# Attention in groups of two batches, residual rows kept on chip, one weight tile rounded per batch

**Trace summary.** How to read it: one execution, slowest core, us unless ns; L and a number is a source line. 1 busy time by engine, 2 the same in 40 slices (tenths; PEclk the granted TensorE clock), 3 DMA queues, 4 the chain that set the end, 5 groups by cost and what they waited for, 6 DMA issues and landing times. The chain is left out here.

```text
span 2246.0 us, 34744 instructions
## 1 busy us (share of the span) xinstructions
PE 1926.8 (86%) x12227; PEld 1110.2 (49%) x12303; DVE 1467.6 (65%) x2539; ACT 574.6 (26%) x1085; POOL 814.1 (36%) x665
## 2 busy tenths in 40 slices
PE   3527988989788855798988999599999999999998
PEld 1214555455566733565655667344444444444443
DVE  1076577652578855677876776377777777777774
ACT  0121231221466632232323323111111111111110
POOL 0154424430232333564644544033333333333332
PEclk8757999999899987999999999799999999999999
DMA  9572412211788853987979885233333233332322
GB/s 308 185 251 96 141 52 103 88 49 35 246 259 269 273 168 105 216 145 160 196 159 199 142 177 137 84 85 71 70 65 75 61 70 70 70 65 61 70 63 50
DMA packets 367985, 291.31 MB, mean 130 GB/s; under 512 B 250054, under 2 KB 278726, under 8 KB 367632
## 3 DMA queue, kind: packets, MB, share of 16 engines
q1 hardware_dynamic: 357744, 268.51, 47.3%
q0 software_dynamic: 10144, 21.53, 3.8%
HBM read 170.87 MB, written 66.90 MB: 106 GB/s over the span
## 5 line engine op out<-in xcount | busy, mean ns | idle before, releaser
L2211 PE MATMUL bank<-gateT,xqT 128*128 128x512 bf16 x1150 | 268.7, 383 | 25.9 <-DMA xqT<-mxb 21.0
L2211 PE MATMUL bank<-upT,xqT 128*128 128x512 bf16 x1200 | 275.7, 379 | 0.0
L2225 PE MATMUL bank<-downT,mhT 128*128 128x512 bf16 x1200 | 269.6, 382 | 6.6 <-DMA mhT<-hb 6.6
L2092 POOL TENSOR_TENSOR hq<-hr,hscale 128x1024 f32<-128x1024 f32 x50 | 95.6, 1912 | 292.8 <-DVE hr L2173 292.8
L2211 PEld LDWEIGHTS bank<-gateT,xqT 128*128 128x128 bf16 x1200 | 118.1, 99 | 167.9 <-DMA xqT<-mxb 21.1
L2225 PEld LDWEIGHTS bank<-downT,mhT 128*128 128x128 bf16 x1200 | 118.0, 98 | 150.4 <-DMA mhT<-hb 7.1
L2211 PEld LDWEIGHTS bank<-upT,xqT 128*128 128x128 bf16 x1200 | 117.6, 98 | 142.1 <-issue 1.0
L1856 PE MATMUL bank<-xgT,wT 128*128 128x400 bf16 x768 | 148.5, 359 | 35.3 <-DVE qT L1748 34.0
L2163 DVE TENSOR_TENSOR hraw<-mact,bank 128x512 f32<-128x512 f32 x100 | 68.3, 683 | 129.8 <-ACT mact L2126 129.8
L2126 ACT ACTIVATE mact<-bank 128x512 f32<-128x512 f32 x100 | 59.2, 592 | 325.5 <-PE bank L2211 325.5
L1279 PE MATMUL bank<-xsT,gu 128*128 128x256 bf16 (+1 forms) x1152 | 130.1, 275 | 0.9 <-DVE xsT L1203 0.8
(11 more groups left out here) (254 smaller groups left out, 3501.3 us busy)
## 6 DMA issues: line engine op xcount, KB each, us to landing
crow<-in_ctx SPq DMA_DIRECT2D x32, 512.0 KB
arow<-in_ctx SPq DMA_DIRECT2D x32, 512.0 KB
gu_raw<-in_L_ffn_w_gate SPq DMA_DIRECT2D x16, 704.0 KB
gu_raw<-in_L_ffn_w_up SPq DMA_DIRECT2D x16, 704.0 KB
slots_d<-zeros SPq DMA_DIRECT2D x4, 2048.0 KB
xs<-slots_d SPq DMA_DIRECT2D x16, 512.0 KB
down_raw<-in_L_ffn_w_down SPq DMA_DIRECT2D x16, 512.0 KB
eout_d<-eo SPq DMA_DIRECT2D x32, 256.0 KB, 2.1
```

The source lines that it names most:

```text
L2092: pool.tensor_tensor(blocks(hq[j][:, :]), blocks(hr[:, :]), wide(hscale[:, :], MXB), ALU.mult).then_inc(hdq_done, 1)
L2211: ins = pe.matmul(bank[2 * u + v][:, :], xqT[k][:, a, c, :], w[:, h, c, i0:i0 + D], start=n == 0, stop=n == 11)
L2225: ins = pe.matmul(bank[6 + k][:, :].rearrange("p (r q) -> p r q", r=4), hT[j][:, a, c, :], downT[:, h, 2 * j + c // 4:16:4, c % 4, :], sta ...
```

**Starting point.**

| what | value |
|---|---|
| median of 3 runs | 2226.33 us |
| profiled execution, its own time | 2248.14 us |
| span of the profiled execution | 2246.0 us |
| PE, DVE, ACT, POOL busy over the span | 86%, 65%, 26%, 36% |
| mean granted TensorE clock | 0.936 |
| attention, first gather to last output product | about 828 to 1428 us of the span |

**Computes.**

```python
x = x + tanh(g_ffn[0]) * moe(layernorm(x))     # top 2 of 16 experts: two gathered rows are added per token
# L1_xattn, for each of 32 batches: 100 rows of x, a cache ctx of 361 rows (both keys and values)
q, k_new, v_new = x @ wq.T, x @ wk.T, x @ wv.T
k, v = concat([ctx, k_new]), concat([ctx, v_new])       # 461 keys
out = softmax(q @ k.T * scale) @ v @ wo.T
x = x + tanh(g_xattn[1]) * out
# L1_ffn: gate_w and up_w (2048 x 512) are rounded to blocks of 32 in fp8, with one scale per block
```

**Patch.** Groups hold two batches. The gathered rows stay in a ring of eight SBUF buffers until they are added up, so x2 is no longer written and read. The projection uses four banks in turn. Tile b is rounded in the course of batches b - 2 to b, in parts on Vector, with three source buffers and two rounded ones; the order of loads and of GpSimd's work follows from this. All engines run through the batches one by one. Shortened:

```diff
-    NB = 4
+    NB = 2
     AHEAD = NB + 1
+    RING = 8
-        xin = [sb(f"xin{k}", [S, D]) for k in range(2)]
-        xres = [sb(f"xres{k}", [S, D]) for k in range(2)]
+        xrow = [sb(f"xrow{k}", [S, D]) for k in range(RING)]
+        pick = [sb(f"apick{n}", [S, 4], U32) for n in range(4)]
...
             def _(sp):
-                def send_x2(n, k):
-                    sp.wait_ge(x2_done, n + 1)
-                    sp.dma_start(x2_d[bass.ds(n * S, S), :], row_of(n, k)).then_inc(signal, 16)
+                def load_x(n):
+                    if n >= RING:
+                        sp.wait_ge(x3_out[n % 2], 16 * ((n - RING) // 2 + 1))
+                        apart(sp)
+                    sp.dma_start(row_of(n), xs_d[n * S:n * S + S, :]).then_inc(x_in[n % RING], 16)
...
-                        sp.dma_start(xres[k][:, :], x2_d[b * S:b * S + S, :]).then_inc(xres_in[k], 16)
...
+                for n in range(4):
+                    load_pick(n)
+                for n in range(3):
+                    load_x(n)
+                for n in range(2):
+                    load_tile(n)
+                load_ctx(0)
+                for n in range(3, 5):
+                    load_x(n)
+                load_tile(2)
+                load_ctx(1)
                 turn_keys(0)
+                load_ctx(2)
...
             def _(pool):
+                for n in range(2):
+                    fetch(n)
+                scale_tile(0)
                 values(0)
+                norm(0)
+                fetch(2)
+                norm(1)
+                fetch(3)
+                norm(2)
+
+                for b in range(B):
+                    if b >= 1:
+                        scale_tile(b)
+                    if b == 0:
+                        values(1)
+                    if b + 2 < B:
+                        values(b + 2)
+                    if b + AHEAD + 1 < B:
+                        fetch(b + AHEAD + 1)
+                    if b + AHEAD < B:
+                        norm(b + AHEAD)
...
             def _(dve):
+                for b in range(B):
+                    t, i, k = b // NB, b % NB, b % 2
+                    if b >= 1:
+                        attended_lo(b - 1)
+                    if b + 1 < B:
+                        tile_divided(b + 1)
+                    dve.wait_ge(s_ps, b + 1)
...
+                    new_values_lo(b)
+                    if b + NB < B:
+                        norm(b + NB)
+                    inverse(b)
+                    if b + 1 < B:
+                        tile_step(b + 1)
+                    dve.wait_ge(pT_hi, b + 1)
...
+                    if b + NB < B:
+                        rows_lo(b + NB)
+                    tile_lo(b)
+                    if b >= 1:
+                        add(b - 1)
+                    if i == NB - 1 and t + 1 < GR:
+                        project_lo(t + 1)
+                    if b + AHEAD < B:
+                        gathered(b + AHEAD)
+                        moments(b + AHEAD)
+                    if b + 1 < B:
+                        tile_rounded(b + 1)
+                    if b + 2 < B:
+                        tile_blocks(b + 2)
...
             def _(pe):
+                    if t >= 1:
+                        pe.wait_ge(w_lo, t * NB)
                     for q in range(8):
-                        if q >= 2 or later(t, 1):
-                            pe.wait_ge(qk_lo, t * 8 + q - 1)
-                        if q < 2 and later(t, 1):
-                            pe.wait_ge(w_lo, t * TILES - 1 + q)
+                        if q >= 4:
+                            pe.wait_ge(qk_lo, t * 8 + q - 3)
+                        if q == 3 and t >= 1:
+                            pe.wait_ge(pT_lo, t * NB)
...
-                                ins = pe.matmul(bank[4 + q % 2][:, 0:NB * S],
+                                ins = pe.matmul(bank[4 + q % 4][:, 0:NB * S],
```

More of the change, by code:

```diff
@@ L1349, in attention_phase @@
         stats, mv, rstd, power = sb("astats", [S, 2, 6]), sb("amv", [S, 2, 2]), sb("arstd", [S, 2]), sb("apower", [S, 1])
[L1350 to L1353, removed]
+        wsrc = [sb(f"awsrc{n}", [P, D]) for n in range(3)]
+        wq_ = [sb(f"awq{n}", [P, D]) for n in range(2)]
+        wscale = [sb(f"awscale{n}", [P, D // MXB]) for n in range(2)]
+        wamax, winv = sb("awamax", [P, D // MXB]), sb("awinv", [P, D // MXB])
+        crow_in, x3_out, got = ([sem(f"{n}{k}") for k in range(2)] for n in ("crow_in", "x3_out", "got"))
+        x_in, pick_in = [sem(f"ax_in{k}") for k in range(RING)], [sem(f"pick_in{n}") for n in range(4)]
+        w_in = [sem(f"aw_in{n}") for n in range(3)]
         first_done, x2_done = sem("first_done"), sem("x2_done")
@@ L1364, in attention_phase, with tile_of, row_of @@
         wo_ps, x3_done = sem("wo_ps"), sem("x3_done")
[L1365 to L1370, removed]
         w_round, w_left, w_dq, w_ps, w_hi, w_lo = (sem(f"aw_{n}") for n in (
             "round", "left", "dq", "ps", "hi", "lo"))
[L1374 to L1410, removed]
+        def tile_of(n):
+            return (gate2, g["gateT"], n // 2) if n % 2 == 0 else (up2, g["upT"], n // 2)
+        def row_of(n):
+            return xrow[n % RING][:, :]
         with nc.Block() as block:
@@ L1444, in load_ctx, with load_tile @@
+                def load_tile(n):
+                    src, _, at = tile_of(n)
+                    if n >= 3:
+                        sp.wait_ge(w_left, n - 2)
+                        apart(sp)
+                    sp.dma_start(wsrc[n % 3][:, :], src[at * P:at * P + P, :]).then_inc(w_in[n % 3], 16)
+                def load_ctx(b):
+                    k = b % 2
+                    sp.dma_start(crow[k][:, 0:2, :], ctx[b, 0:256, :].rearrange("(c p) d -> p c d", p=P)
                                  ).then_inc(crow_in[k], 16)
-                    sp.dma_start(crow[k][0:LAST, 2, :], row[256:CTX, :]).then_inc(crow_in[k], 16)
+                    sp.dma_start(crow[k][0:LAST, 2, :], ctx[b, 256:CTX, :]).then_inc(crow_in[k], 16)
@@ L1456, in turn_keys @@
                             V[b % 3][0:rows, r, :, :].rearrange("p h d -> p (h d)")).then_inc(kT_in[b % 2], 16)
[L1458 to L1462, removed]
-                for n in range(2):
[L1464 to L1469, removed]
@@ L1470, in _ @@
-                turn_keys(0)
[L1471 to L1500, removed]
-                        sp.dma_start(xres[k][:, :], x2_d[b * S:b * S + S, :]).then_inc(xres_in[k], 16)
[L1502 to L1513, removed]
@@ new lines, in _ @@
+                for n in range(2):
+                    load_tile(n)
[4 more added lines that the diff above has]
+                load_ctx(1)
+                turn_keys(0)
+                load_ctx(2)
+                for n in range(4, 6):
+                    load_pick(n)
+                for b in range(B):
+                    if b + 6 < B:
+                        load_pick(b + 6)
+                    if b + 5 < B:
+                        load_x(b + 5)
+                    if b + 3 < B:
+                        load_tile(b + 3)
+                    if b == 0:
+                        turn_keys(1)
+                        load_ctx(3)
+                    if b + 2 < B:
+                        turn_keys(b + 2)
+                    if b + 4 < B:
+                        load_ctx(b + 4)
+                    if b >= 1:
+                        send(b - 1)
@@ L1517, in _ @@
+                send(B - 1)
                 for k in range(2):
@@ L1522, in _, with norm @@
                 st = Steps(pool, pool_c)
-                pool.memset(V[0][:, 2, :, :], 0.0).then_inc(const_set, 1)
-                pool.memset(V[1][:, 2, :, :], 0.0).then_inc(const_set, 1)
-                pool.memset(V[2][:, 2, :, :], 0.0).then_inc(const_set, 1)
                 pool.memset(power[:, :], -0.5).then_inc(const_set, 1)
+                for k in range(3):
+                    pool.memset(V[k][:, 2, :, :], 0.0).then_inc(const_set, 1)
                 pool.memset(prob[:, KEYS:], 0.0).then_inc(const_set, 1)
                 pool.wait_ge(const_set, 5)
-                def norm(n, k):
+                def norm(n):
+                    k = n % 2
                     pool.wait_ge(stat_done, n + 1)
@@ L1559, in scale_tile @@
                     apart(pool)
-                    pool.tensor_tensor(blocks(wq_[n][:, :]), blocks(wq_[n][:, :]), wide(wscale[n][:, :], MXB),
+                    pool.tensor_tensor(blocks(q[:, :]), blocks(q[:, :]), wide(wscale[n % 2][:, :], MXB),
                                        ALU.mult).then_inc(w_dq, 1)
-                for n in range(NB):
-                    fetch(n, n % 2, (0, n))
                 for n in range(2):
-                    norm(n, n)
-                    fetch(n + NB, n, (1, n))
+                    fetch(n)
@@ L1567, in _ @@
+                scale_tile(0)
                 values(0)
-                for n in range(2, NB + 1):
-                    norm(n, n % 2)
```

(237 more changed lines are left out.)

185 lines of the change are left out of this document (62 added, 123 removed).

**Outcome.** The kernel now needs 1.2% more time.

| what | before | after |
|---|---|---|
| median of 4 runs | 2229.46 us | 2257.62 us |
| ratio | | 1.0121, 95% interval 1.0088 to 1.0154 |
| profiled execution, its own time | 2248.14 us | 2258.95 us |
| span of the profiled execution | 2246.0 us | 2257.0 us |
| mean granted TensorE clock | 0.936 | 0.938 |

What follows compares the result with a forecast made beforehand. TensorE was taken to pace the attention stage, with 57.6 us of idle time to win. 18 us off the loop plus 18 to 22 off the ramp took 2226 to about 2188 us, range 2162 to 2220.

Steps and rivals of the forecast that it cites:

- What should go: Attention stage: most projection stops for evictions, the round trip of x2 through DRAM and its late adds would go.
- The projection's gaps: TensorE's stops for evictions with two banks, 5.48 us in one group; mostly removed, about 35 us over seven boundaries.
- the waits for the add of x2: Late adds: TensorE waited 21.2 us ahead of the output product, Vector 34.7 us ahead of the add; to go.
- The lead to the first score: Ramp before the loop: two batches normalised and projected instead of four, 18 us less, 8 us of it moving into the loop.
- A product of 200 columns: Projection on TensorE: about 0.087 us each, set between 0.17 us for 400 columns and 0.045 us for 100.
- twice the number costs about 4 us: Projection on TensorE: doubling the number of products by halving their columns to 200 adds about 4 us in all.
- The step that failed: Loop: Vector 12 us a batch against TensorE's 10.9 us, made up during every second batch's projection; 28 us idle stay.
- The sum: Attention loop: 481 + 8 + 4 + 28 = 521 us, 18 less; with the ramp 36 to 40 us saved.
- 8 + 4 us: TensorE work added to the loop: 8 us of projection moved from the ramp, 4 us for twice the products.
- the same savings: Whole kernel: 18 us off the loop and 18 to 22 us off the ramp, together 36 to 40 us.
- The strongest way to the other side: Rival: Vector, slowed beside GpSimd, and fixed-order waits pace batches at 17.5 us; loop 560 us, time about 2230 us; no chance of its own.

Runs made afterwards that it cites:

- Relieving Vector alone: Changed kernel with Vector rounding two whole tiles between the evictions of each projection again, all else kept: 2272.05 us, ratio 1.0139.
- both chains cut: Changed kernel with two tiles rounded between each projection's evictions and the tile transposed after the next group's rows: 2179.5 us, ratio 0.9778.

**Why the prediction was wrong.**

The main cause: the change took the rounding of the weights out of the projection, where Vector then stood idle between evictions, and put it into one unbroken row with the gather, the moments and the evictions of two batches. Vector worked 26.8 us back to back between two projections, while TensorE was busy for 22.0 us of them. And GpSimd, in its fixed order, scaled a tile only after the standard deviation that needs those moments, ahead of TensorE's transposition and output product. TensorE waited 64.4 us for the tile in 29 batches, and behind some of these waits its clock fell, so that the output products took 107.4 us in place of 91.6 us. With two tiles rounded during each projection and the transposition moved behind the next group's rows, all else of the change kept, the kernel took 2179.5 us instead of 2257.6 us, 2.2% less than the kernel before. With the tiles left spread as they were, and only the gather and the moments of every second batch moved into the projection's gaps, it took 2205.6 us, 1.5% less than the kernel before. Groups of two, four banks and rows kept on chip are thus not what made it slower, and the spreading of the tiles alone isn't either: it is how Vector's and GpSimd's work was ordered around it. That GpSimd's order holds the tile up is read from the timelines; no run changed that order itself.

Point by point:

- What should go went. The projection's gaps, estimated at 35 us over seven boundaries, are down to 1.7 us in the whole stage, and the waits for the add of x2 have left the list.
- The lead to the first score was to become 18 us shorter; it fell from 69.6 to 49.9 us, by 19.7 us.
- A product of 200 columns was put at 0.087 us; 96 of them take 8.40 us, 0.0875 us each. That twice the number costs about 4 us was not borne out: all products of the projection were busy for 148.5 us before and 137.2 us after. The price of 0.17 us for 400 columns came from a stretch at granted clock 1.00; behind the 5.48 us gap, at 0.89, 72 of them took 13.8 us, 0.19 us each.
- The step that failed: "I estimate Vector at 12 us a batch against 10.9 us of TensorE without projection, made up during the projection in every second batch; 28 us of idle time stay". Vector took 437.3 / 32 = 13.7 us a batch, and 68.7 us of TensorE's idle time in the attention loop stayed. Two things were missed in it. First, nothing is made up during the projection, since Vector's order holds only evictions there, which come at TensorE's pace with 0.66 us of idle time before nearly each, 87 us of idle time in the loop; moving gather and moments (2.4 us) of every second batch into these gaps gave 2205.55 us. Second, more instructions run beside GpSimd's: the 16-column instruction of the scales took 1295 ns on average instead of 381 ns, and the first step of the rounding 1021 instead of 417 ns. That is about 29 and 19 us of the 57 us that Vector's busy time rose by in the loop; the evictions of the projection, twice as many of half the width, added 11 us, and the division by the scales became 7 us shorter. With GpSimd's scaling cut to one block of 16 the two instructions took 174 and 438 ns. The instruction of the scales, over the whole execution before and after:

```profile
L95 DVE TENSOR_SCALAR awscale<-awamax 128x16 f32<-128x16 f32 x32 | 12.2, 381 | 1.1
```

```profile
L95 DVE TENSOR_SCALAR awscale<-awamax 128x16 f32<-128x16 f32 x32 | 41.4, 1295 | 1.1
```

- The sum gave a loop of 521 us; it took 568.3 us: 41 us more of idle time than was put down, and 7 us more of busy time. The busy time rose by 18.7 us where 8 + 4 us were put down for the projection, but the projection was not where it rose: its products in the loop took 128.0 us before and 126.4 us after. The output products, whose number stayed, took 15.8 us more, behind the waits:

```profile
L1913 PE MATMUL bank<-wT,oT 128*100 128x512 bf16 x384 | 91.6, 390 | 22.4 <-issue 21.2
```

```profile
L1837 PE MATMUL bank<-wT,oT 128*100 128x512 bf16 x384 | 107.4, 439 | 1.2 <-ACT oT L1549 1.2
```

- A term that was put at nothing: the savings were read from stages of an execution of 2248.14 us and taken off the median of 2226 us. From the profiled execution the same savings give about 2210 us, and the profiled execution after took 2258.95 us. So of the 70 us between forecast and measurement some 47 us are the loop, and 22 us are the distance of that execution from the median, which no stage accounts for.
- The strongest way to the other side was described nearly as it came: Vector, slowed beside GpSimd and in its fixed order, with 17.5 us a batch, 560 us of loop and about 2230 us. Slower by over 0.5% was given a chance of 0.08, and the range ended at 2220 us, below the 2257.6 us measured; the loop took 568.3 us. It left out the chain through GpSimd.

Two chains reach TensorE nearly together in the kernel after: gather, moments, GpSimd's standard deviation and scaled tile, transposition (tile done at 1200.63 us); and Vector's own order, the same gather, the parts of two tiles and only then the eviction that the output product needs (done at 1200.36 us). They misled the tests of one of them. Moving the transposition alone gave 2242.9 us: Vector's eviction then held up the output product (54.2 us of waits that are new). Relieving Vector alone gave 2272.1 us, slower than the change itself: the tiles delayed the projection's last evictions, the moments ended 2.4 us after the start of the scores instead of 1.2 us, and the scaling waits behind them. Together the two edits gave 2179.5 us.

On the instructions held up by GpSimd, the Trainium skill, page "SBUF — State Buffer", section "Who interferes with whom", says that Vector in a two-port mode, or with two inputs in SBUF against a GpSimd instruction that reads SBUF, shares a port pair with GpSimd, and that whoever comes second is blocked until the first is done. In the kernel after, the instruction of the scales, which takes 174 ns with GpSimd's scaling cut short, started at 1198.09 us and ended at 1199.47 us, and GpSimd's subtraction beside it ran from 1198.18 to 1199.44 us. The trace agrees in that the one ends with the other. It doesn't show who came second, as Vector's recorded start is the earlier by 0.09 us, and no run shows whether the instruction ran in a two-port mode.

**What to carry to other kernels.**

Before work is moved out of a stretch where an engine idles, count what it must then do back to back between two of its fixed waits, with the durations it has beside GpSimd and not the shortest ones; idle time only helps if the program's order puts work into it (here 87 us of it between evictions stayed unused). Follow a handed-on result through the order of every engine it passes: a tile rounded early was still late, since GpSimd stood in front of another batch's statistics. Where two chains end within half a microsecond of each other, cut both before one is judged. And take savings that were read from a profiled execution off the time of that execution, not off a median that lies elsewhere.

**What the runs showed of the hardware.**

Behind some of the new waits TensorE also lost clock. In the kernel after, TensorE was busy for 0.37 us between 1161.2 and 1164 us; then the granted clock averaged 0.62 from 1164.5 to 1169 us, between its two levels of 1.2 and 2.4 GHz, and the 12 matmuls of an output product took 4.44 us instead of 2.75 us:

```profile
1164.05 0.66 PE L1857 MATMUL bank<-ident,awq 128*128 128x128 f32 x4 [2.48 <-POOL awq L1494]
1164.55 4.44 PE L1837 MATMUL bank<-wT,oT 128*100 128x512 bf16 x12
```

Behind an equal wait of 2.48 us, ended at 1200.68 us, the clock stayed at 1.00. So this doesn't happen at every wait. The difference of 1.69 us is that between the two lengths, 13.6 and 15.3 us, of the batches after a projection. With both chains cut, where the waits are gone, the 384 matmuls of the output products took 88.3 us instead of 107.4 us.
